# The output bias of a cross attention kernel as an accumulating matmul instead of an addition to the residual rows

## The chip, the cores and the metric

The kernel runs on one core of one Trainium2 chip. The metric is the device time of one execution in microseconds. Engines are named as the profile names them: PE is TensorE, PEld its weight loads, DVE VectorE, ACT ScalarE, POOL GpSimd, SP SyncE.

## The reference

Sixteen batches of 256 queries of width 256 attend to 77 keys each, in 16 heads of width 16. Inputs and outputs are float32.

```
Q = (x @ Wq.T + bq)   K = (ctx @ Wk.T + bk)   V = (ctx @ Wv.T + bv)      # split into 16 heads
attn = softmax(Q K^T / sqrt(16));   context = attn V
output = context @ W_o.T + b_o
x = output + query
return (x - mean(x)) / sqrt(var(x) + 1e-5) * ln_gamma + ln_beta
```

The value bias `bv` passes through the softmax unchanged (the weights of a row sum to one), so the kernel leaves it out of V and adds `bv @ W_o.T` to `b_o` once. That sum is the "output bias" here, a row of 256 numbers (`bo_sb`, held alike on all 128 partitions).

## The kernel before, in words

Every product is made of three matmuls on numbers split into a high part of reduced precision (float32r) and the low rest (`wo_h`, `wo_l`, `ctx_h`, `ctx_l`, `xT_h`, `xT_l` and so on), all accumulated in PSUM.

A setup (to about 33 us) loads and splits weights, projects keys and values for four batches at a time, and projects the first queries. On DVE `output_bias` (line 985) adds the projected value bias to `b_o`.

Then steps `s` = 0 to 18 follow, one batch of scores each, software pipelined over batches. `step` is written once for each engine, and the order of the calls in it is the order of the work; engines meet only at semaphores. In step `s`:

- PE (line 415) goes through five units `u`. In each it makes two score tiles (`score_tile`, 3 matmuls each, tile `ps_s`), and between them it does, by a table by hand: the scores whose maxima the next batch needs (`max_scores`, `ps_d`), the weighting of V with the exponentials (`weigh`, `ps_acc`, 20 small matmuls a call), the transposes of the context of batch s-1 (`turn_context`, L509) and, at the end of `u` = 4, the output projection of batch s-1 (`project_out`, line 513: for each of two row blocks `qt` six matmuls of 256 columns into one half of bank `ps_x[1]`). In even steps up to 12 it also projects the queries of two batches (`next_q`, 6 matmuls of 512 columns in each of `u` = 0 and `u` = 1); `next_q(0)` waits for `x_lo`, which is the split of the next x into `xT_h` (ACT) and `xT_l` (DVE). So steps come in pairs, an odd one in which x is split and an even one in which queries are projected. Steps 13 to 15 have no queries left.
- ACT makes two exponentials a unit, `p` (float32) and `p_h` (float16), and other conversions, `ctx_h` (L695) and `xT_h` among them.
- POOL (line 1038) subtracts, `p_l = p - p_h` (L1046), once a unit; `exponentials` may be only two units ahead of it. After unit 2 it adds beta to the result of batch s-3 (L1054). After unit 3 it adds the output bias to the x rows of batch s-1 in place (L1063, `x_biased`). At the end of the step it makes the reciprocal root of the variance (L1069, L1075).
- DVE (line 836) makes maxima (L854), normalises the context (L864, L871), makes `ctx_l`, adds projection and biased x rows (`residual`, line 883, writes `y`), takes statistics of it (L895), centres and scales with gamma (`centre`, L909, writes `result`), and in odd steps up to 11 splits x (`split_x` line 807, through the helper `lo`, L768). In step 15 alone the bias is added on DVE (`bias_x`, L880) instead of on POOL.
- SP loads the x rows of batch s in step s (line 327), two batches before `residual` reads them, and stores results.

After the last scores, step 16 does its projection in two halves, each for 128 of the 256 context columns.

Of the kernel before, what the change touches and what calls it, by code (L numbers as in the profile page):

```python
# [38 lines left out]
F32 = mybir.dt.float32  # L39
# [34 lines left out]
VROW = HALVES * VP * VW  # L74
LN_EPS = 1e-5
# [55 lines left out]
def cross_attention_kernel(nc, xT, x, cT, wqT, wkT, wvT, woT, bias_cols, bias_rows, ident,  # L131
                           minus_low, minus_high, out):
    ctx = ExitStack()
    with ctx:
# [3 lines left out]
        def sem(name):  # L138
            return ctx.enter_context(nc.semaphore(name))
# [23 lines left out]

        stats_all = sb("stats", [P, 2, QT, 6], F32)
# [54 lines left out]
        bo_done = sem("bo_done")  # L219
        pe_bo, pe_k, pe_v = sem("pe_bo"), sem("pe_k"), sem("pe_v")  # L220
# [9 lines left out]
        pe_o, x_biased, y_done = sem("pe_o"), sem("x_biased"), sem("y_done")  # L230
# [115 lines left out]
        def _(pe):  # L346
# [68 lines left out]
            def step(S, between={}):  # L415
# [97 lines left out]
                def project_out(*halves):  # L513

                    S.wait(pe, ctx_lo, 1, halves[-1] if s == B else 0)
                    if S.project_q:
                        S.wait(pe, q_lo_done, 1, 4)
                    else:
                        S.wait(pe, y_done, 1, -1)
                    if s == 1:  # L520
                        pe.wait_ge(w_lo, 4)
                    for qt in range(QT):
                        for k in halves:

                            ins = chunk(ps_x[1][:, qt * D:(qt + 1) * D],
                                        lambda a, k: (ctx_h, ctx_l)[a][:, k, qt * P:(qt + 1) * P],
                                        lambda b, k: (wo_h, wo_l)[b][:, k, :], k,
                                        k == 0 and (qt == 0 or len(halves) == HALVES))
                    if HALVES - 1 in halves:
                        ins.then_inc(pe_o, 1)  # L530
# [232 lines left out]
        def _(dve):  # L763
# [11 lines left out]
            v_.memset(maxima[:], 0.0).then_inc(cleared_m, 1)  # L775

# [59 lines left out]
            def step(S, between={}):  # L836
# [39 lines left out]
                def bias_x():  # L876

                    slot = (s - 1) % 2
                    S.wait(dve, ld_x[slot], 8, 8 - 8 * slot)
                    v_.tensor_tensor(x_rows[:, slot], x_rows[:, slot], bo_sb.unsqueeze(1).broadcast_to([P, QT, D]),  # L880
                                     ALU.add).then_inc(x_biased, 1)

                def residual():

                    if s == 2:
                        dve.wait_ge(v_low, V_TASKS)
                    S.wait(dve, pe_o, 1, -1)
                    S.wait(dve, x_biased, 1, -1)
                    if not last:
                        S.wait(dve, centred, QT, -2 * QT)  # L890
                    v_.tensor_tensor(y_s.rearrange("p t d -> p (t d)"), ps_x[1][:],
                                     x_rows[:, s % 2].rearrange("p t d -> p (t d)"), ALU.add).then_inc(y_done, 1)
# [71 lines left out]
                when(s == B - 1, (bias_x,))  # L964
# [20 lines left out]
            def output_bias():  # L985

                dve.wait_ge(ld_rows, 16)
                dve.wait_ge(pe_bo, 1)
                v_.tensor_tensor(bo_sb, ps_s[1][:, 0, :], bo_sb, ALU.add).then_inc(bo_done, 1)

# [14 lines left out]
        def _(pool):  # L1005
# [32 lines left out]
            def step(S):  # L1038
                s = S.first
                for u in range(UNITS):  # L1040
# [15 lines left out]
                    if u == 3 and S.output and s != B - 1:  # L1056

                        slot = (s - 1) % 2
                        xr = x_rows[:, slot]
                        S.wait(pool, ld_x[slot], 8, 8 - 8 * slot)  # L1060
                        if s == 1:
                            pool.wait_ge(bo_done, 1)
                        g_.tensor_tensor(xr, xr, bo_sb.unsqueeze(1).broadcast_to([P, QT, D]), ALU.add).then_inc(x_biased, 1)  # L1063
# [46 lines left out]
```

## Time and profile before

| | us |
|---|---|
| median of 3 runs | 227.6 (227.59, 227.6, 232.7) |
| the profiled execution, its own time | 227.75 |
| its span | 225.9 |

| engine | busy us | share |
|---|---|---|
| PE | 203.4 | 90% |
| PEld | 190.3 | 84% |
| POOL | 183.9 | 81% |
| DVE | 181.3 | 80% |
| ACT | 172.0 | 76% |

The span runs from the first to the last instruction of the profiled execution; 1.85 us of its own time lie around it. The duration of a matmul in the profile includes its way through the array, so matmuls in a row overlap: their cost in a stream is the distance between two starts, not the duration. The granted clock of PE is 9 or more tenths in all slices but the last.

### The profile page before, as it was taken

To read this page: it belongs to the slowest core of one execution; us is meant where nothing else is said; L and a number is where in the kernel's file an instruction comes from. 1 tells how busy PE (TensorE), PEld (TensorE's weight loads), DVE (VectorE), ACT (ScalarE), POOL (GpSimd) and SP (SyncE) were. 2 spreads that over 40 slices of the span, in tenths; PEclk is the share of its full clock that TensorE was granted. 3 is DMA by queue.
4 is the path that set the end of the run, shared out by engine and by line. 5 is a ranking of instruction groups with operands and counts; after the bars stand their busy time and mean duration, and the time that the engine had idled before them with its cause. 6 is when DMAs were issued, how large, how long until landed. Compare 5 with 4: busy or idle time off the path is not lost.

```text
span 225.9 us, 6883 instructions
## 1 busy us (share of the span) xinstructions
PE 203.4 (90%) x2740; PEld 190.3 (84%) x2740; DVE 181.3 (80%) x378; ACT 172.0 (76%) x313; POOL 183.9 (81%) x163
## 2 busy tenths in 40 slices
PE   0999999899999899989999899989998999999830
PEld 0997799799999789988999799969997999998720
DVE  5699977468778978987988888897889788885494
ACT  4589579778879769896889688968896887887530
POOL 9999464786388958997699869985999499999973
PEclk9999999999999999999999999999999999999995
DMA  6947321434721153115321432143124111211022
GB/s 204 328 79 208 63 55 52 149 99 154 201 65 46 49 147 98 51 52 138 94 59 49 128 70 90 52 124 80 50 72 80 46 49 49 78 65 49 0 96 93
DMA packets 24808, 20.96 MB, mean 93 GB/s; under 512 B 10554, under 2 KB 21953, under 8 KB 24776
## 3 DMA queue, kind: packets, MB, share of 16 engines
q1 hardware_dynamic: 23544, 19.26, 30.3%
q10 hardware_dynamic: 1232, 1.26, 1.9%
q8 instruction: 21, 0.34, 0.6%
q14 instruction: 11, 0.09, 0.1%
HBM read 11.32 MB, written 4.19 MB: 69 GB/s over the span
## 4 chain that ended last, share of the span: by engine, by line
POOL 35%; PE 29%; DVE 12%; issue 12%; ACT 8%; DMA 2%; POOLq 0%; DVEq 0%; ACTq 0%
POOL p_l L1046 22%; PE ps_x L348 12%; PE ps_s L348 8%; DVE xT_l L768 6%; PE ps_acc L348 5%; POOL result L1054 5%; POOL x_rows L1063 4%; POOL rs_y L1075 3%; PE ps_d L348 3%; ACT p_h L688 3%; DVE result L909 2%; DMA w_raw<-in_wkT 2%; ACT ctx_h L695 1%; POOL rs_v L1069 1%; DVE vrest L800 1%
## 5 line engine op out<-in xcount | busy, mean ns | idle before, releaser
L1046 POOL TENSOR_TENSOR p_l<-p,p_h 128x512 f16<-128x512 f32 x80 | 100.6, 1264 | 29.0 <-ACT p_h L688 28.1
L854 DVE TENSOR_REDUCE maxima<-ps_d 128x4 f32<-128x308 f32 x128 | 57.2, 465 | 12.0 <-PE ps_d L348 10.8
L687 ACT ACTIVATE p<-ps_s 128x512 f32<-128x512 f32 x80 | 47.5, 594 | 18.0 <-PE ps_s L348 16.9
L348 PE MATMUL ps_s<-q_low,kblk 128*128 128x256 f32 x192 | 47.5, 282 | 1.1 <-issue 1.0
L348 PE MATMUL ps_acc<-vblk,p_h 128*128 128x34 bf16 (+1 forms) x960 | 47.0, 182 | 0.5 <-POOL p_l L1046 0.4
L688 ACT ACTIVATE p_h<-ps_s 128x512 f16<-128x512 f32 x80 | 47.3, 591 | 0.0
L348 PEld LDWEIGHTS ps_acc<-vblk,p_h 128*128 128x128 f16 x960 | 42.6, 96 | 4.8 <-issue 1.9
L348 PE MATMUL ps_acc<-vblk,p_l 128*128 128x34 bf16 (+1 forms) x640 | 45.1, 181 | 0.0
L348 PE MATMUL ps_s<-q_lo,kblk 128*128 128x256 f32 x160 | 45.0, 281 | 0.0
L348 PE MATMUL ps_d<-kblk,q_low 128*128 128x308 f32 x128 | 41.6, 329 | 0.2 <-DVE maxima L854 0.2
L348 PEld LDWEIGHTS ps_acc<-vblk,p_l 128*128 128x128 f16 x640 | 38.7, 96 | 0.0
L348 PEld LDWEIGHTS ps_s<-q_low,kblk 128*128 128x128 f32 x192 | 35.5, 188 | 1.7 <-issue 1.1
L348 PE MATMUL ps_s<-q_high,kblk 128*128 128x256 f32 x128 | 33.1, 301 | 0.0
L348 PEld LDWEIGHTS ps_s<-q_lo,kblk 128*128 128x128 f32 x160 | 30.2, 189 | 0.1
L909 DVE SCALAR_TENSOR_TENSOR result<-y,meanvar,rows_sb 128x256 f32<-128x256 f32 x30 | 27.9, 968 | 0.1
L348 PEld LDWEIGHTS ps_d<-kblk,q_low 128*128 128x128 f32 x128 | 23.9, 188 | 2.3 <-DVE maxima L854 0.6
L348 PEld LDWEIGHTS ps_s<-q_high,kblk 128*128 128x128 f32 x128 | 23.0, 188 | 0.0
L1063 POOL TENSOR_TENSOR x_rows<-x_rows,rows_sb 128x512 f32<-128x512 f32 x15 | 21.7, 1445 | 0.0
L1054 POOL TENSOR_TENSOR result<-result,rows_sb 128x512 f32<-128x512 f32 x15 | 19.3, 1287 | 1.0 <-ACT result L729 1.0
L348 PE MATMUL ps_x<-wo_h,ctx_h 128*128 128x256 f32 x64 | 19.3, 301 | 0.9 <-DVE ctx_l L768 0.9
L768 DVE TENSOR_TENSOR ctx_l<-ps_x,ctx_h 128x512 fp32r<-128x512 f32 (+1 forms) x16 | 10.8, 674 | 11.0 <-ACT ctx_h L695 11.0
L647 ACT ACTIVATE q_low<-ps_x,cols_sb 128x512 fp32r<-128x512 f32 x16 | 11.0, 690 | 9.3 <-PE ps_x L348 8.4
(90 smaller groups left out, 458.8 us busy)
## 6 DMA issues: line engine op xcount, KB each, us to landing
xT_raw<-in_xT SPq DMA_DIRECT2D x8, 512.0 KB, 3.9
x_rows<-in_x SPq DMA_DIRECT2D x16, 256.0 KB, 2.9
out_dram<-result SPq DMA_DIRECT2D x15, 256.0 KB, 2.2
kblk<-kT SPq DMA_DIRECT2D x64, 38.5 KB, 2.3
c_raw<-in_cT ACTq DMA_DIRECT2D x4, 308.0 KB, 3.9
vblk<-vparts SPq DMA_DIRECT2D x4, 184.1 KB
rows_sb<-in_bias_rows SPq DMA_DIRECT2D x1, 384.0 KB, 6.4
kblk<-kblk SPq DMA_DIRECT2D x3, 96.0 KB, 2.4
```

What stands on the lines that cost most here:

```text
L348: return nc.tensor.matmul(o, w, m, start=start, stop=stop, skip_group_check=True)
L647: nc.scalar.activation(q_low[slot][:, f], ps_x[f][:], add, bias=bq_sb[:, f:f + 1])
L687: nc.scalar.activation(p32[:, n % P32SLOTS], ps_s[n % 2][:], ACT.Exp, scale=SCALE)
L688: nc.scalar.activation(p_h[:, n % PSLOTS], ps_s[n % 2][:], ACT.Exp, scale=SCALE).then_inc(exp16, 1)
L695: nc.scalar.activation(ctx_h[:, f:f + n], bank[:, at:at + n * SQ].rearrange("p (f q) -> p f q", q=SQ), copy).then_inc(ctx_hi, 1)
L768: return v_.tensor_tensor(out_, whole, hi.bitcast(F32), ALU.subtract)
L854: v_.tensor_reduce(maxima[:, t, h0:h0 + DMAX_HEADS], ps_d[((DMAX + 1) * (s + 1) + j) % 2][:, 0:DMAX_HEADS * SKV] .rearrange("p (h k) -> p ...
L909: v_.scalar_tensor_tensor(result[:, o, t], y_s[:, t], meanvar[:, t, 0:1], gamma_sb, ALU.subtract, ALU.mult).then_inc(centred, 1)
L1046: g_.tensor_tensor(p_l[:, n % PSLOTS], p32[:, n % P32SLOTS], p_h[:, n % PSLOTS], ALU.subtract).then_inc(rest16, 1)
L1054: g_.tensor_tensor(r, r, beta_sb.unsqueeze(1).broadcast_to([P, QT, D]), ALU.add).then_inc(result_done, 1)
L1063: g_.tensor_tensor(xr, xr, bo_sb.unsqueeze(1).broadcast_to([P, QT, D]), ALU.add).then_inc(x_biased, 1)
L1075: g_.tensor_tensor(rs_y[:, slot], rs_v[:, slot], minus_half[:], ALU.pow).then_inc(root_done, 1)
```

## The change

The output bias is no longer added to the x rows. It is split, once, into a high part in float32r (`bo_parts`, all rows) and the low rest, which is written over rows 32 to 63 of `bo_parts`. A 128 by 128 tile `pick` is zero but for ones in rows 0 and 32. So `pick` transposed times `bo_parts` is, in every output row, high part plus low rest of the bias. `project_out` issues this matmul (256 columns) once for each `qt`, ahead of the six of the projection, and it opens the accumulation. DVE's step 15 addition and POOL's additions are gone, and `residual` waits for the load of the x rows instead of for `x_biased`.

```
--- before.py
+++ after.py
@@ -72,6 +72,7 @@
 V_SPLIT = GROUP
 V_PARTS = ((0, V_SPLIT), (V_SPLIT, B))
 VROW = HALVES * VP * VW
+BO_LOW = 32
 LN_EPS = 1e-5
 SCALE = 1.0 / math.sqrt(DK)
 EXP_SHIFT = 10 * math.log(2.0)
@@ -161,6 +162,7 @@
         shift, warm = sb("shift", [P, 1], F32), sb("warm", [P, 1], F32)
         recip = sb("recip", [P, HALVES, QT, HH], F32)
 
+        bo_parts, pick = sb("bo_parts", [P, D], F32R), sb("pick", [P, P], F32R)
         stats_all = sb("stats", [P, 2, QT, 6], F32)
         meanvar_all = sb("meanvar", [P, 2, QT, 2], F32)
         rs_v, minus_half = sb("rs_v", [P, 2, QT], F32), sb("minus_half", [P, QT], F32)
@@ -217,6 +219,8 @@
         w_hi, w_lo = sem("w_hi"), sem("w_lo")
         c_hi, c_lo = sem("c_hi"), sem("c_lo")
         bo_done = sem("bo_done")
+        bo_hi, bo_split = sem("bo_hi"), sem("bo_split")
+        pick_cleared, pick_set = sem("pick_cleared"), sem("pick_set")
         pe_bo, pe_k, pe_v = sem("pe_bo"), sem("pe_k"), sem("pe_v")
         k_hi, k_lo = sem("k_hi"), sem("k_lo")
         v_hi, v_rest1, v_mid, v_low = sem("v_hi"), sem("v_rest1"), sem("v_mid"), sem("v_low")
@@ -227,7 +231,7 @@
         pe_s, exp16, rest16 = sem("pe_s"), sem("exp16"), sem("rest16")
         pe_e, rec_done, norm_done = sem("pe_e"), sem("rec_done"), sem("norm_done")
         pe_t, ctx_hi, ctx_lo = sem("pe_t"), sem("ctx_hi"), sem("ctx_lo")
-        pe_o, x_biased, y_done = sem("pe_o"), sem("x_biased"), sem("y_done")
+        pe_o, y_done = sem("pe_o"), sem("y_done")
         stats_done, var_done = sem("stats_done"), sem("var_done")
         half_set, eps_added, root_done = sem("half_set"), sem("eps_added"), sem("root_done")
         centred, scaled, result_done, finished = sem("centred"), sem("scaled"), sem("result_done"), sem("finished")
@@ -519,13 +523,16 @@
                         S.wait(pe, y_done, 1, -1)
                     if s == 1:
                         pe.wait_ge(w_lo, 4)
+                        pe.wait_ge(bo_split, 1)
+                        pe.wait_ge(pick_set, 2)
                     for qt in range(QT):
+                        if 0 in halves:
+                            mm(ps_x[1][:, qt * D:(qt + 1) * D], pick[:], bo_parts[:], qt == 0 or len(halves) == HALVES, False)
                         for k in halves:
 
                             ins = chunk(ps_x[1][:, qt * D:(qt + 1) * D],
                                         lambda a, k: (ctx_h, ctx_l)[a][:, k, qt * P:(qt + 1) * P],
-                                        lambda b, k: (wo_h, wo_l)[b][:, k, :], k,
-                                        k == 0 and (qt == 0 or len(halves) == HALVES))
+                                        lambda b, k: (wo_h, wo_l)[b][:, k, :], k, False)
                     if HALVES - 1 in halves:
                         ins.then_inc(pe_o, 1)
 
@@ -773,6 +780,10 @@
             v_.memset(shift[:], -EXP_SHIFT / SCALE).then_inc(shift_set, 1)
             v_.memset(kblk[:, 0].bitcast(F32), 0.0).then_inc(cleared_k[0], 1)
             v_.memset(maxima[:], 0.0).then_inc(cleared_m, 1)
+            v_.memset(pick[:].bitcast(F32), 0.0).then_inc(pick_cleared, 1)
+            dve.wait_ge(pick_cleared, 1)
+            v_.memset(pick[0:1].bitcast(F32), 1.0).then_inc(pick_set, 1)
+            v_.memset(pick[BO_LOW:BO_LOW + 1].bitcast(F32), 1.0).then_inc(pick_set, 1)
 
             def weight_lo(n):
                 w, (hi, low) = weights[n]
@@ -873,19 +884,12 @@
                                      recip[:, f].unsqueeze(3).broadcast_to([P, QT, HH, DK]),
                                      ALU.mult).then_inc(norm_done, 1)
 
-                def bias_x():
-
-                    slot = (s - 1) % 2
-                    S.wait(dve, ld_x[slot], 8, 8 - 8 * slot)
-                    v_.tensor_tensor(x_rows[:, slot], x_rows[:, slot], bo_sb.unsqueeze(1).broadcast_to([P, QT, D]),
-                                     ALU.add).then_inc(x_biased, 1)
-
                 def residual():
 
                     if s == 2:
                         dve.wait_ge(v_low, V_TASKS)
                     S.wait(dve, pe_o, 1, -1)
-                    S.wait(dve, x_biased, 1, -1)
+                    S.wait(dve, ld_x[s % 2], 8, -8 * (s % 2))
                     if not last:
                         S.wait(dve, centred, QT, -2 * QT)
                     v_.tensor_tensor(y_s.rearrange("p t d -> p (t d)"), ps_x[1][:],
@@ -961,7 +965,6 @@
                 when(s == B, (context_lo_part, 1))
                 when(S.norm, (statistics, 1))
                 when(S.output and s < B, (denominators, 1))
-                when(s == B - 1, (bias_x,))
                 if S.norm:
                     S.wait(dve, stats_done, QT, -QT)
                 when(S.maxima, (max_of, 4))
@@ -987,6 +990,11 @@
                 dve.wait_ge(ld_rows, 16)
                 dve.wait_ge(pe_bo, 1)
                 v_.tensor_tensor(bo_sb, ps_s[1][:, 0, :], bo_sb, ALU.add).then_inc(bo_done, 1)
+                dve.wait_ge(bo_done, 1)
+                v_.tensor_copy(bo_parts[:], bo_sb).then_inc(bo_hi, 1)
+                low = slice(BO_LOW, 2 * BO_LOW)
+                dve.wait_ge(bo_hi, 1)
+                lo(bo_parts[low], bo_sb[low], bo_parts[low]).then_inc(bo_split, 1)
 
             def split_second_x():
                 dve.wait_ge(x_hi, 2)
@@ -1053,14 +1061,6 @@
                         S.wait(pool, scaled, QT, -2 * QT)
                         g_.tensor_tensor(r, r, beta_sb.unsqueeze(1).broadcast_to([P, QT, D]),
                                          ALU.add).then_inc(result_done, 1)
-                    if u == 3 and S.output and s != B - 1:
-
-                        slot = (s - 1) % 2
-                        xr = x_rows[:, slot]
-                        S.wait(pool, ld_x[slot], 8, 8 - 8 * slot)
-                        if s == 1:
-                            pool.wait_ge(bo_done, 1)
-                        g_.tensor_tensor(xr, xr, bo_sb.unsqueeze(1).broadcast_to([P, QT, D]), ALU.add).then_inc(x_biased, 1)
 
                 if S.norm:
                     slot = s % 2
```

## Rows read from the trace of the kernel before

**Rows 1.** Page part 1: engine busy us (share of span) x instructions.

```profile
PE 203.4 (90%) x2740; PEld 190.3 (84%) x2740; DVE 181.3 (80%) x378; ACT 172.0 (76%) x313; POOL 183.9 (81%) x163
```

**Rows 2.** Page part 4: the chain that ended last, share by line.

```profile
POOL p_l L1046 22%; PE ps_x L348 12%; PE ps_s L348 8%; DVE xT_l L768 6%; PE ps_acc L348 5%; POOL result L1054 5%; POOL x_rows L1063 4%; POOL rs_y L1075 3%; PE ps_d L348 3%; ACT p_h L688 3%; DVE result L909 2%; DMA w_raw<-in_wkT 2%; ACT ctx_h L695 1%; POOL rs_v L1069 1%; DVE vrest L800 1%
```

**Rows 3.** Page part 5: cost group of the bias add on POOL.

```profile
L1063 POOL TENSOR_TENSOR x_rows<-x_rows,rows_sb 128x512 f32<-128x512 f32 x15 | 21.7, 1445 | 0.0
```

**Rows 4.** Windows over a step pair: us, busy per engine, clock, DMA.

```profile
103.50:127.00 23.50, 22.60 (x327) 21.21 (x326) 20.16 (x44) 19.23 (x36) 19.94 (x19) 1.00 0.29 82
```

**Rows 5.** Timeline, PE, steps 6 to 8: start us, duration us, instruction, [idle <-releaser].

```profile
111.63 0.36 PE L348 MATMUL ps_x<-wo_h,ctx_h 128*128 128x256 f32 x1
111.84 0.28 PE L348 MATMUL ps_x<-wo_l,ctx_h 128*128 128x256 f32 x1
...
113.13 0.28 PE L348 MATMUL ps_s<-q_low,kblk 128*128 128x256 f32 x1
...
122.97 0.28 PE L348 MATMUL ps_s<-q_low,kblk 128*128 128x256 f32 x1
...
123.83 0.30 PE L348 MATMUL ps_d<-kblk,q_low 128*128 128x308 f32 x1
125.03 0.50 PE L348 MATMUL ps_x<-xT_h,wq_h 128*128 128x512 f32 x1 [0.90 <-DVE xT_l L768]
125.37 0.40 PE L348 MATMUL ps_x<-xT_l,wq_h 128*128 128x512 f32 x1
125.61 0.40 PE L348 MATMUL ps_x<-xT_h,wq_l 128*128 128x512 f32 x1
```

**Rows 6.** Timeline, DVE, end of step 7, same columns.

```profile
120.31 0.69 DVE L768 TENSOR_TENSOR ctx_l<-ps_x,ctx_h 128x512 fp32r<-128x512 f32 x1 [0.70 <-ACT ctx_h L695]
120.92 1.82 DVE L909 SCALAR_TENSOR_TENSOR result<-y,meanvar,rows_sb 128x256 f32<-128x256 f32 x2
122.66 2.31 DVE L768 TENSOR_TENSOR xT_l<-xT_raw,xT_h 128x1024 fp32r<-128x1024 f32 x1
```

**Rows 7.** Timeline, POOL, end of step 7.

```profile
121.12 1.34 POOL L1046 TENSOR_TENSOR p_l<-p,p_h 128x512 f16<-128x512 f32 x1
122.42 1.47 POOL L1063 TENSOR_TENSOR x_rows<-x_rows,rows_sb 128x512 f32<-128x512 f32 x1
123.86 2.14 POOL L1046 TENSOR_TENSOR p_l<-p,p_h 128x512 f16<-128x512 f32 x1
```

**Rows 8.** By tile xT_l: count, duration ns min/median/max, first and last start.

```profile
L768 DVE TENSOR_TENSOR xT_l<-xT_raw,xT_h x8: 1224/2306/2312, 12.5 to 169.6; 128x1024 fp32r<-128x1024 f32 x8
```

**Rows 9.** Timeline, ACT, second exponential of step 7's last unit.

```profile
123.00 0.57 ACT L688 ACTIVATE p_h<-ps_s 128x512 f16<-128x512 f32 x1
```

**Rows 10.** Timeline, PE, first matmul of steps 13 and 14.

```profile
183.44 0.28 PE L348 MATMUL ps_s<-q_low,kblk 128*128 128x256 f32 x1
...
193.31 0.28 PE L348 MATMUL ps_s<-q_low,kblk 128*128 128x256 f32 x1
```

**Rows 11.** Timeline, DVE, before the first weights and around the bias sum.

```profile
3.51 0.11 DVE L775 MEMSET maxima<- 128x64 f32 x1
5.13 0.69 DVE L768 TENSOR_TENSOR wk_l<-w_raw,wk_h 128x512 fp32r<-128x512 f32 x1 [1.51 <-ACT wk_h L617]
...
31.79 0.41 DVE L989 TENSOR_TENSOR rows_sb<-ps_s,rows_sb 128x256 f32<-128x256 f32 x1
33.60 1.28 DVE L800 TENSOR_TENSOR vrest<-ps_acc,vparts 77x512 f32<-77x512 f32 x2 [1.40 <-ACT vparts L637]
```

**Rows 12.** Timeline, POOL, beside the bias sum.

```profile
31.22 2.79 POOL L1019 TENSOR_TENSOR vparts<-vrest,vparts 77x512 bf16<-77x512 f32 x2 [2.20 <-ACT vparts L642]
```

**Rows 13.** Timeline, PE, step 15 and the last output matmul.

```profile
208.91 0.24 PE L348 MATMUL ps_acc<-vblk,p_h 128*128 128x34 bf16 x3 [0.44 <-POOL p_l L1046]
...
217.14 0.28 PE L348 MATMUL ps_x<-wo_h,ctx_l 128*128 128x256 f32 x1
```

**Rows 14.** Timeline, DVE, the centring of the last batch but one.

```profile
217.06 1.46 DVE L909 SCALAR_TENSOR_TENSOR result<-y,meanvar,rows_sb 128x256 f32<-128x256 f32 x2
```

More of the change, by code:

```diff
@@ L74 @@
 VROW = HALVES * VP * VW
+BO_LOW = 32
 LN_EPS = 1e-5
@@ L162, in cross_attention_kernel @@
         recip = sb("recip", [P, HALVES, QT, HH], F32)
+        bo_parts, pick = sb("bo_parts", [P, D], F32R), sb("pick", [P, P], F32R)
         stats_all = sb("stats", [P, 2, QT, 6], F32)
@@ L219, in cross_attention_kernel @@
         bo_done = sem("bo_done")
+        bo_hi, bo_split = sem("bo_hi"), sem("bo_split")
+        pick_cleared, pick_set = sem("pick_cleared"), sem("pick_set")
         pe_bo, pe_k, pe_v = sem("pe_bo"), sem("pe_k"), sem("pe_v")
@@ L229, in cross_attention_kernel @@
         pe_t, ctx_hi, ctx_lo = sem("pe_t"), sem("ctx_hi"), sem("ctx_lo")
-        pe_o, x_biased, y_done = sem("pe_o"), sem("x_biased"), sem("y_done")
+        pe_o, y_done = sem("pe_o"), sem("y_done")
         stats_done, var_done = sem("stats_done"), sem("var_done")
@@ L521, in project_out @@
                         pe.wait_ge(w_lo, 4)
+                        pe.wait_ge(bo_split, 1)
+                        pe.wait_ge(pick_set, 2)
                     for qt in range(QT):
+                        if 0 in halves:
+                            mm(ps_x[1][:, qt * D:(qt + 1) * D], pick[:], bo_parts[:], qt == 0 or len(halves) == HALVES, False)
                         for k in halves:
@@ L526, in project_out @@
                                         lambda a, k: (ctx_h, ctx_l)[a][:, k, qt * P:(qt + 1) * P],
-                                        lambda b, k: (wo_h, wo_l)[b][:, k, :], k,
-                                        k == 0 and (qt == 0 or len(halves) == HALVES))
+                                        lambda b, k: (wo_h, wo_l)[b][:, k, :], k, False)
                     if HALVES - 1 in halves:
@@ L775, in _ @@
             v_.memset(maxima[:], 0.0).then_inc(cleared_m, 1)
+            v_.memset(pick[:].bitcast(F32), 0.0).then_inc(pick_cleared, 1)
+            dve.wait_ge(pick_cleared, 1)
+            v_.memset(pick[0:1].bitcast(F32), 1.0).then_inc(pick_set, 1)
+            v_.memset(pick[BO_LOW:BO_LOW + 1].bitcast(F32), 1.0).then_inc(pick_set, 1)
             def weight_lo(n):
@@ L874, in normalize @@
                                      ALU.mult).then_inc(norm_done, 1)
[L876 to L881, printed above, removed]
                 def residual():
@@ L887, in residual @@
                     S.wait(dve, pe_o, 1, -1)
-                    S.wait(dve, x_biased, 1, -1)
+                    S.wait(dve, ld_x[s % 2], 8, -8 * (s % 2))
                     if not last:
@@ L963, in step @@
                 when(S.output and s < B, (denominators, 1))
-                when(s == B - 1, (bias_x,))
                 if S.norm:
@@ L989, in output_bias @@
                 v_.tensor_tensor(bo_sb, ps_s[1][:, 0, :], bo_sb, ALU.add).then_inc(bo_done, 1)
+                dve.wait_ge(bo_done, 1)
+                v_.tensor_copy(bo_parts[:], bo_sb).then_inc(bo_hi, 1)
+                low = slice(BO_LOW, 2 * BO_LOW)
+                dve.wait_ge(bo_hi, 1)
+                lo(bo_parts[low], bo_sb[low], bo_parts[low]).then_inc(bo_split, 1)
             def split_second_x():
@@ L1055, in step @@
                                          ALU.add).then_inc(result_done, 1)
[L1056 to L1063, printed above, removed]
                 if S.norm:
```

## The prediction

> **What bounds the kernel now.** I first read the busy shares: PE leads with 90% of the span, but its busy time overlaps itself, so the share doesn't say that it is the bound [rows 1]. The chain that ended last puts 22% on POOL's `p_l` and 4% on the bias addition that the change removes [rows 2]; the cost groups say that this addition comes 15 times at 1.445 us, 21.7 us in all [rows 3]. Read alone, the chain promises a large gain. So I went to the timelines of one pair of steps (103.5 to 127 us; the pairs of steps 3 to 12 repeat it), in which PE is busy 22.60 of 23.50 us, POOL 19.94 and DVE 20.16 [rows 4].
>
> PE's starts show what is really bound. In odd step 7 its first score matmul starts at 113.13 and that of the next step at 122.97, 9.84 us later, and between them a matmul follows on a matmul [rows 5]. Steps 13 and 14, which split no x and project no queries, are 9.87 us apart [rows 10]. PE has no slack in such a step. POOL's work for it comes to nearly the same length, so POOL turns up on the chain, but as a tie.
>
> In the even step PE does wait. From 122.97 to 123.83 seven starts follow at 0.12 us each; the next, the first of `next_q(0)`, was due at about 123.97 and comes at 125.03, released by `xT_l` [rows 5]. That is 1.06 us, and the second comes 0.34 us behind it against 0.24 for the third, 0.1 more. I count 1.1 us for each of the even steps 4, 6, 8, 10 and 12, the five in which this wait stands.
>
> Why is `xT_l` late? DVE comes to it at 122.66, and it lasts 2.31 us [rows 6]. The same instruction takes 1.224 us at its fastest and 2.306 in the median [rows 8]. Beside it POOL runs the bias addition from 122.42 for 1.47 us, and then a `p_l` of 2.14 us from 123.86 [rows 7]. So `xT_l` got nowhere until 123.86, took its 1.1 us to 124.97, and `p_l` stood still in that time. POOL and DVE shut each other out for a whole instruction here. The bias addition thus sits just where it delays the operand that PE waits for.
>
> **The change, part by part.**
>
> *Two more matmuls for each `project_out`.* In the projection of step 6, eleven distances lie between the starts at 111.84 and 113.13, 0.117 us each [rows 5]. The new ones have the same shape and type. The dearer first one after the small matmuls (0.21 to the next start) is paid by whichever comes first. Bounds: 0.117 as the spacing, 0.21 if each paid the change of kind; the first is nearest, since both sit among their like. For steps 1 to 14, in which PE runs without slack, 14 x 2 x 0.117 = +3.3 us, all on the path. The new matmuls stand behind PE's waits for `ctx_lo` and `y_done`, which are unchanged; behind them wait the next scores and the `residual` of the next step.
>
> Here a page gives another price. The Trainium skill, "TensorE: Matmul & The Clock Gate", section "Back-to-back issue gap", states measured spacings of 81 ns at 128 columns and 131 ns at 512 for streams of weight load and matmul; an estimate halfway in columns from those figures is about 98 ns, by which this term would be 2.7 us instead of 3.3. The rows here show more, and I use the rows.
>
> *POOL's addition goes (15 times), so does DVE's in step 15.* The 21.7 us themselves are cover, not path, by the odd steps above. What counts is the hole it leaves. In step 7 POOL's `p_l` of unit 3 starts at 121.12 and ends at 122.46 [rows 7]; the next one needs the exponential that starts at 123.00 and ends at 123.57 [rows 9]. So POOL idles from 122.46 to about 123.6, DVE starts `xT_l` at 122.66 and needs 1.2 us: done at about 123.85. PE wants it at 123.97 plus 0.24 for the new matmuls = 124.2. The wait is gone with 0.35 us to spare: 5 x -1.1 = -5.5 us. What comes before `xT_l` on DVE (`ctx_l` at 120.31, centring from 120.92 [rows 6]) hangs on ACT and on PE's transposes, and moves with PE. Next to be late is nothing until PE itself: with the wait gone a pair takes 2 x 9.84 + 2.8 (12 matmuls of 512 columns at 0.24 [rows 5]) + 4 x 0.117, about 23.0 us, against 20.2 busy on DVE and 19.9 - 2.9 = 17 on POOL [rows 3, 4]. Bounds: -5.5 (all) and 0 (below).
>
> *Setup.* Clearing `pick` is a fill of 128 columns and two of one row, with two waits: a fill of 64 columns took 0.11 us and 1.5 us of idle time lie behind it [rows 11], so nothing. The split of the bias comes after the sum at 31.79 (0.41 us). DVE then idles 1.40 us until 33.60 [rows 11], and a copy and a subtraction of 256 columns at 0.41 each would fit. But both read SBUF alone, and POOL is at work from 31.22 for 2.79 us, to 34.01 [rows 12]. By the shutting out seen above, each may have to wait for a POOL instruction to end. If the copy waits for the first of its two (about 32.7) and the subtraction for the second, set back by the copy (about 34.4), DVE comes to the work of 33.60 at 34.8. Bounds 0 and +1.2 us; maxima that PE needs in step 0 stand behind it, and DVE has idle time to catch up, so I take the middle, +0.6.
>
> *The end.* In step 15 PE waited 0.44 us for a `p_l` [rows 13], late because POOL had carried additions in step 14 and DVE's in step 15 held it up once more. Both go. Bounds 0 and -0.44; other waits of the exponentials' chain will show in its place, so I count -0.3, against which stand +0.2 for this step's two new matmuls. The two of step 16 are hidden: the last output matmul starts at 217.14 and ends at 217.42, while DVE is centring from 217.06 for 1.46 us [rows 13, 14] before it can read the bank. Sum -0.1.
>
> *The new wait of `residual` on the load* is for data asked for two steps earlier, so nothing. SP's queue is untouched.
>
> Sum: +3.3 - 5.5 + 0.6 - 0.1 = -1.7 us, against the profiled execution's own 227.75 (span 225.9 and 1.85 around it): 226.05. The median of the runs, 227.6, stands 0.15 below; so 226.0.
>
> **Rivals.**
>
> *The wait for `xT_l` stays (slower).* Place: the same five even steps. If DVE's way to `xT_l` (context, centring, which POOL's beta addition and `p_l` also block) slips by more than the 0.35 us to spare, the wait returns, and from 1.1 + 0.35 us of slip on nothing is gained. Price: +3.3 + 0.6 - 0.1 = +3.8, so 231.4. Against it: that part of DVE's work ran at its place beside the same POOL instructions before. Chance 0.10.
>
> *POOL takes the port first (slower).* If `p_l` of unit 4 starts before `xT_l`, that is if DVE arrives after 123.6 instead of at 122.66, `xT_l` waits 1.17 us for it and ends at about 126.0, 1.8 us after PE wants it. Price against before: 5 x (1.8 - 1.1) + 3.8 = +7.3, so 235. The time of 1.0 us between the two speaks against it. Chance 0.03. The rule that stands beside this is in the Trainium skill, "SBUF — State Buffer", section "SBUF: two separate sides": VectorE with two SBUF inputs and GpSimd share a port pair as an exclusive lock, and who starts first keeps it for the whole instruction. The trace agrees: `xT_l` 2.31 beside 1.22 us.
>
> *The new matmuls fall into gaps (faster).* If the chain is right that POOL paces the steps and PE only looks full, PE's stream has room once POOL is faster, and the 3.3 us cost nothing: 226.0 - 3.3 = 222.7. For it speaks the tie on the chain [rows 2]; against it, that PE's 9.84 us hold no start without its neighbour, and that of PE's 0.90 us without work in the pair the one wait for `xT_l` takes all [rows 4, 5]. Chance 0.07.
>
> *The change does not free what it says (in between).* The wait for `xT_l` is only halved, because another POOL instruction moves into the hole, and the setup costs its upper end: 226.0 + 5 x 0.55 + 0.6 = 229.3. Chance 0.10.
>
> **How the numbers follow.** The forecast, 226.0, has 0.70; its own range is 224.9 (setup hidden, cheap matmuls) to 227.6 (setup 1.2, a fifth of the wait kept). A measurement of this kernel can tell about 2% from no change, which is below 223.0 and above 232.2. The range 224.0 to 229.0 holds the forecast's whole band and most of the mixed case, and leaves out the slower rivals and the faster one. Faster by over 2%: 0.05, most of the case with gaps, whose time lies just under 223.0. Slower by over 2%: 0.04, the port case and the tail of the first rival. Within 2%: 0.91.
>
> **What would show it.** In the profile after: `xT_l` near 1.2 us in odd steps with POOL idle before its unit 4 `p_l`, and that `p_l` near 1.2 instead of 2.14; no wait of PE for `xT_l`; 14 PE matmul starts where 12 were, an odd step of 10.08 and a pair near 23.0 us; DVE's bias split ending near 34 or later, with the maxima behind it shifted; POOL near 162 us busy. It is wrong if the pair stays near 23.9 with the wait in it, or if an odd step stays at 9.84, which would mean that PE was not bound there.

## The result, and the profile after

Many executions of any version, the kernel before included, take 2 to 5 us more, in the setup, so medians mix the two, and comparisons here go by the ratio of the undisturbed executions to those of the kernel before on the same chip, by the fastest ones, and by the lengths of the steps, which are the same in both.

| | median us | fastest us | profiled execution | its span |
|---|---|---|---|---|
| before | 230.15 (6 runs; 227.6 in the three shown ahead) | 227.57 | 227.75 | 225.9 |
| after | 227.25 (6 runs) | 224.84 | 225.38 | 223.4 |

The ratio after to before is 0.989 (0.987 to 0.991): 2.5 us faster, under the 2% that a measurement of this kernel tells from no change. Predicted were 226.0 (224.0 to 229.0) and "within 2%". The forecast's case came true; two of its small terms did not come out as argued.

Page of the kernel after, part 1 (busy us, share, instructions), then part 4 (chain by line), then the cost group of `p_l` in part 5 (busy, mean ns | idle before it, released by).

```profile
PE 206.4 (92%) x2772; PEld 194.8 (87%) x2772; DVE 177.7 (80%) x382; ACT 170.8 (76%) x313; POOL 158.6 (71%) x148
```

```profile
PE ps_s L352 25%; PE ps_x L352 21%; PE ps_acc L352 18%; PE ps_d L352 9%; POOL p_l L1054 3%; PE ps_x L513 3%; DMA w_raw<-in_wkT 2%; POOL result L1062 1%; PE ps_d L448 1%; POOL rs_y L1075 1%; DVE xT_l L775 1%; DVE vrest L811 1%; DVE maxima L865 1%; DVE q_lo L778 1%; ACT vparts L649 1%
```

```profile
L1054 POOL TENSOR_TENSOR p_l<-p,p_h 128x512 f16<-128x512 f32 x80 | 95.7, 1201 | 50.0 <-ACT p_h L695 49.8
```

POOL lost 25 us of work: 21.7 us of additions [rows 3], and 4.9 us of `p_l`, which had taken 100.6 us and is held up less now. The chain, which had put 22% on `p_l` [rows 2], puts 3% on it, and PE's share of the chain rose from 29% to 76%. The span fell by 2.5 us only. A chain that changes owner so completely for 1% of the time was a tie before.

The window from the first score matmul of step 6 to that of step 8, against [rows 4]:

```profile
100.14:122.89 22.75, 22.75 (x330) 21.60 (x329) 19.20 (x44) 19.00 (x36) 16.20 (x16) 1.00 0.31 85
```

PE is now busy for all of it, POOL for 16.2 us. The PE timeline across the change of step, against [rows 5]:

```profile
121.16 0.36 PE L352 MATMUL ps_x<-bo_parts,pick 128*128 128x256 f32 x1
121.36 0.29 PE L352 MATMUL ps_x<-wo_h,ctx_h 128*128 128x256 f32 x1
121.48 0.28 PE L352 MATMUL ps_x<-wo_l,ctx_h 128*128 128x256 f32 x1
...
121.95 0.28 PE L352 MATMUL ps_x<-wo_h,ctx_l 128*128 128x256 f32 x1
122.07 0.28 PE L352 MATMUL ps_x<-bo_parts,pick 128*128 128x256 f32 x1
122.19 0.28 PE L352 MATMUL ps_x<-wo_h,ctx_h 128*128 128x256 f32 x1
...
122.89 0.28 PE L352 MATMUL ps_s<-q_low,kblk 128*128 128x256 f32 x1
...
123.75 0.30 PE L352 MATMUL ps_d<-kblk,q_low 128*128 128x308 f32 x1
123.89 0.39 PE L352 MATMUL ps_x<-xT_h,wq_h 128*128 128x512 f32 x1
124.12 0.39 PE L352 MATMUL ps_x<-xT_l,wq_h 128*128 128x512 f32 x1
```

A new matmul costs one start distance, 0.12 us (122.07 to 122.19). The first one takes 0.20 us, as the first after the small matmuls did before (0.21), as argued. The first matmul on the new queries now starts 0.14 us behind its neighbour instead of 1.20 [rows 5]. The other side of that, on DVE and then POOL, against [rows 6, 7, 8]:

```profile
120.45 1.88 DVE L913 SCALAR_TENSOR_TENSOR result<-y,meanvar,rows_sb 128x256 f32<-128x256 f32 x2
122.26 1.21 DVE L775 TENSOR_TENSOR xT_l<-xT_raw,xT_h 128x1024 fp32r<-128x1024 f32 x1
```

```profile
120.71 1.34 POOL L1054 TENSOR_TENSOR p_l<-p,p_h 128x512 f16<-128x512 f32 x1
123.25 1.25 POOL L1054 TENSOR_TENSOR p_l<-p,p_h 128x512 f16<-128x512 f32 x1 [1.20 <-ACT p_h L695]
```

```profile
L775 DVE TENSOR_TENSOR xT_l<-xT_raw,xT_h x8: 1210/1213/2125, 13.2 to 167.8; 128x1024 fp32r<-128x1024 f32 x8
```

`xT_l` starts in POOL's hole, which lasts from 122.05 to 123.25, and takes 1.21 us. It ends at 123.47, so the next `p_l` starts 0.22 us before it is done, and takes 1.25 us. (The `xT_l` of 2.12 us is in the setup, at 23.12.)

**Where the 2.5 us came from.** The first score matmul of a step marks its start. Lengths in us:

| | before | after |
|---|---|---|
| step 0 starts | 33.12 | 33.72 |
| steps 0 and 1 | 20.72 | 20.88 |
| an odd step (3 to 13), and step 14 | 9.85 | 10.08 |
| step 2 (no wait for `xT_l`) | 12.45 | 12.69 |
| an even step, 4 to 12 | 13.57 | 12.68 |
| step 15 starts | 203.16 | 201.25 |
| from there to the end of the span | 22.74 | 22.15 |

Each step pays 0.235, and five even steps get back 1.13 each. The start is 0.60 later, steps 0 to 14 are 2.51 shorter, the end 0.59 shorter: -2.5.

### The profile page after: what moved, and what is told of

Its sections match the earlier page's. It is cut to its first block, busy times and chain, and to the rows that moved or that the text cites. A ratio compares the mean times of both kernels' runs of the same rounds, so it can differ in the third digit from the quotient of the medians.

```text
span 223.4 us, 6936 instructions
## 1 busy us (share of the span) xinstructions
PE 206.4 (92%) x2772; PEld 194.8 (87%) x2772; DVE 177.7 (80%) x382; ACT 170.8 (76%) x313; POOL 158.6 (71%) x148
## 3 DMA queue, kind: packets, MB, share of 16 engines
q10 hardware_dynamic: 1232, 1.26, 1.9%
## 4 chain that ended last, share of the span: by engine, by line
PE 76%; issue 6%; POOL 6%; DVE 5%; ACT 3%; DMA 2%; POOLq 0%; DVEq 0%; ACTq 0%
PE ps_s L352 25%; PE ps_x L352 21%; PE ps_acc L352 18%; PE ps_d L352 9%; POOL p_l L1054 3%; PE ps_x L513 3%; DMA w_raw<-in_wkT 2%; POOL result L1062 1%; PE ps_d L448 1%; POOL rs_y L1075 1%; DVE xT_l L775 1%; DVE vrest L811 1%; DVE maxima L865 1%; DVE q_lo L778 1%; ACT vparts L649 1%
## 5 line engine op out<-in xcount | busy, mean ns | idle before, releaser
L1054 POOL TENSOR_TENSOR p_l<-p,p_h 128x512 f16<-128x512 f32 x80 | 95.7, 1201 | 50.0 <-ACT p_h L695 49.8
L352 PE MATMUL ps_x<-wo_h,ctx_h 128*128 128x256 f32 x64 | 17.9, 280 | 0.0
L352 PE MATMUL ps_x<-wo_h,ctx_l 128*128 128x256 f32 x64 | 17.9, 279 | 0.0
L352 PE MATMUL ps_x<-wo_l,ctx_h 128*128 128x256 f32 x64 | 17.8, 279 | 0.0
```

What stands on the lines that cost most here:

```text
L352: return nc.tensor.matmul(o, w, m, start=start, stop=stop, skip_group_check=True)
L1054: g_.tensor_tensor(p_l[:, n % PSLOTS], p32[:, n % P32SLOTS], p_h[:, n % PSLOTS], ALU.subtract).then_inc(rest16, 1)
```

## The experiments

Lines on PE's waits are from the timeline: start, duration, instruction, [idle before <- what ended it]. The edits are excerpts: `...` stands for what is left out, and so are the semaphores of the added instructions and the waits on them.

**1. `relief_only`: the additions gone, nothing in their place.** The kernel leaves the output bias out.

```
 for qt in range(QT):
-    if 0 in halves:
-        mm(ps_x[1][...], pick[:], bo_parts[:], ...)
     ...                                # the first matmul of the projection opens the accumulation again
```

> The changed kernel without the two matmuls in the output projection and still without the additions on GpSimd and VectorE, so the output bias is left out. Theory A (TensorE's own stream sets every step; the addition cost time only because it kept VectorE's xT_l from starting, five times, and because of two additions late in the run): odd steps stay at 9.85 us as before, even steps fall from 13.57 to about 12.43, the end gains 0.8; against before 5 x 1.13 + 0.8 = 6.5 us less, about 221.1 where before has 227.6. Theory B (GpSimd's load paces the steps, as the chain of before reads): odd steps fall below 9.85, up to 1.4 us each, and the time is 219 or less.

Measured: ratio 0.973 (0.968 to 0.979), fastest 221.72. Odd steps 9.85, even ones 12.46, no wait of PE for `xT_l`. Relieving POOL of 1.45 us in every step did not shorten an odd step by a hundredth; its chain share was no bound. So the relief alone is worth 5.9 us, and the matmuls take 3.1 of them back.

**2. `matmuls_only`: the additions back (POOL's, and DVE's in step 15), and the matmuls kept** (with `pick` all zero, so that the bias counts once).

```
-            v_.memset(pick[0:1].bitcast(F32), 1.0)...
+            v_.memset(pick[0:1].bitcast(F32), 0.0)...
             ...
+                    if u == 3 and S.output and s != B - 1:
+                        g_.tensor_tensor(xr, xr, bo_sb..., ALU.add).then_inc(x_biased, 1)
```

> The changed kernel with GpSimd's and VectorE's additions of the bias put back; the tile pick is all zero, so the two matmuls add nothing. Theory A: odd steps 10.08 (9.85 + 2 x 0.117); in the even steps the longer projection of the odd step before lets TensorE arrive 0.24 later at the same late xT_l, so its wait shrinks from 1.1 to 0.9 and the even step stays at 13.6. In all 9 x 0.235 + 0.2 at the end = +2.3 us, about 229.9. Theory B (gaps in TensorE's stream take the matmuls in, GpSimd paces): odd steps stay 9.85 and the time 227.6 to 228.

Measured: ratio 1.009 (1.007 to 1.012), fastest 229.59. Odd steps 10.08, but even steps 13.52, no longer than before. PE in step 8:

```profile
129.56 0.30 PE L352 MATMUL ps_d<-kblk,q_low 128*128 128x308 f32 x1
130.44 0.50 PE L352 MATMUL ps_x<-xT_h,wq_h 128*128 128x512 f32 x1 [0.58 <-DVE xT_l L775]
```

The wait is 0.58 instead of 0.90: the matmuls delay PE, `xT_l` comes when it came before, and the wait shrinks by what they cost. So the two effects do not simply add: matmuls alone cost 2.0 us (229.59 against 227.57), relief alone gives 5.9, and both together give 2.7 instead of the 3.9 of their sum. The 1.2 between them is 5 x 0.235: alone, the matmuls hide in the five waits that the relief takes away.

**3. `hole_add`, `even_add`, `hole_memset`: after, with six extra POOL operations on scratch.** One addition of the same shape, in odd steps 1 to 11 (where the bias addition stood) or in even steps 2 to 12; or, in the odd ones, three fills of 128x512.

```
+                    if u == 3 and s % 2 == 1 and s <= 11:      # even_add: s % 2 == 0 and 2 <= s <= 12
+                        g_.tensor_tensor(scratch[:], gamma_sb..., beta_sb..., ALU.add).then_inc(extra, 1)
                         # hole_memset: three times g_.memset(scratch[:], 0.0)
```

> The changed kernel with an addition of the same size (gamma + beta into a tile that nobody reads) on GpSimd after unit 3 of the odd steps 1 to 11 only, the place where the bias addition stood. Theory A: xT_l takes 2.3 us again instead of 1.2, TensorE waits for it 0.85 us in the even steps 4 to 12, even steps 13.5 instead of 12.67, about 4.4 us slower than the changed kernel: 229.2 against 224.9. Theory B (only GpSimd's total load matters, of which there is now slack): under 1 us slower, and the same as even_add.

> The same addition as in hole_add, also six times, but after unit 3 of the even steps 2 to 12. Theory A: no xT_l beside it, so even steps stay 12.67, xT_l 1.2 us, and the time is that of the changed kernel, 224.9 within 0.4. Theory B: as slow as hole_add.

> The changed kernel with three fills of 128x512 (about 1.4 us in all, they write but do not read) on GpSimd where hole_add has its addition. Theory A1 (what holds VectorE's two-input instruction back is GpSimd reading the same memory, as in the Trainium skill, page SBUF — State Buffer, section SBUF: two separate sides; the row at 12.5 us, 1.22 us beside a fill, points to it): xT_l 1.2 us, even steps 12.67, the time of the changed kernel, 224.9. Theory A2 (any GpSimd instruction holds it back): xT_l about 2.3 us, even steps 13.5, about 229.

| | fastest us | even step | PE's wait for `xT_l` | `xT_l` median |
|---|---|---|---|---|
| hole_add, ratio 1.005 (1.002 to 1.008) | 228.99 | 13.52 | 0.57 to 0.60, five times | 2.310 |
| even_add, fastest of 4 executions, no ratio | 224.88 | 12.68 | none | 1.214 |
| hole_memset, fastest of 4 executions, no ratio | 224.72 | 12.68 | none | 1.215 |

The same instruction, as often, costs 4.1 us in one place and nothing in the other; the five even steps, 0.84 us longer each, say the same without leaning on a single fastest execution. That settles place against load. Timelines of POOL and DVE at the end of a step 7, first with the addition:

```profile
128.32 1.48 POOL L1068 TENSOR_TENSOR scratch<-rows_sb 128x512 f32<-128x512 f32 x1
129.75 2.15 POOL L1055 TENSOR_TENSOR p_l<-p,p_h 128x512 f16<-128x512 f32 x1
```

```profile
128.56 2.32 DVE L776 TENSOR_TENSOR xT_l<-xT_raw,xT_h 128x1024 fp32r<-128x1024 f32 x1
```

then with the fills:

```profile
126.65 1.69 POOL L1070 MEMSET scratch<- 128x512 f32 x3
128.31 1.17 POOL L1055 TENSOR_TENSOR p_l<-p,p_h 128x512 f16<-128x512 f32 x1
```

```profile
126.91 1.21 DVE L776 TENSOR_TENSOR xT_l<-xT_raw,xT_h 128x1024 fp32r<-128x1024 f32 x1
```

With the addition `xT_l` starts 0.24 us after it, stands still until 129.80, and then holds up `p_l` in turn (2.15 us). Beside fills that last longer (1.69 us) it runs at full speed: a POOL that is busy does no harm, one that reads SBUF does. The Trainium skill, "SBUF — State Buffer", section "SBUF: two separate sides", makes this very exception, that an operation of VectorE with two SBUF inputs conflicts only with a GpSimd operation that reads SBUF; the trace agrees, with 1.215 against 2.310 us.

**4. `moved`: before, with the additions of steps 3 to 13 in even steps.** There are no new matmuls. In the even steps 2 to 12 POOL adds the bias to batch s after unit 1 and to batch s-1 after unit 3, so the first of the two waits for a load that is issued in the same step. Steps 1 and 14 stay as they were.

```
+                        if u == 3 and (s % 2 == 0 or s == 1):
+                            todo.append(s - 1)
+                        if u == 1 and s % 2 == 0 and 2 <= s <= 12:
+                            todo.append(s)
                         ...                # for each in todo: wait for its load, add the bias
```

> The kernel before, without any of the change's matmuls; only the places of GpSimd's additions differ: in the odd steps 3 to 13 there is none, and the even steps 2 to 12 make two, that of batch s-1 after unit 3 as before and that of batch s after unit 1. Theory A: xT_l finds the port free (1.2 us), TensorE no longer waits for it, even steps 12.44 (13.57 - 1.13), odd steps 9.85: 5.65 us less than before, about 222.0 where before has 227.6, and some 3 us less than the changed kernel. Rival: GpSimd's second addition waits for the x rows or holds up the unit 2 subtraction, exponentials fall behind in the even steps, and half or more of the gain is lost, 225 or more.

Measured: ratio 1.049 (1.041 to 1.056), fastest 238.47 where about 222.0 was expected: a plain miss by 16.5 us. `xT_l` did fall to 1.21 us. But the rows of batch s are loaded in step s itself, and SP issues them late. Timelines of SP's queue, POOL and PE about the unit 1 of step 8:

```profile
136.87 0.37 SPq L316 DMA_DIRECT2D xT_raw<-in_xT  x1
137.28 5.12 SPq L274 DMA_DIRECT2D kblk<-kT  x8
142.45 1.49 SPq L327 DMA_DIRECT2D x_rows<-in_x  x1
```

```profile
140.94 1.17 POOL L1046 TENSOR_TENSOR p_l<-p,p_h 128x512 f16<-128x512 f32 x1 [0.86 <-ACT p_h L688]
146.34 1.45 POOL L1067 TENSOR_TENSOR x_rows<-x_rows,rows_sb 128x512 f32<-128x512 f32 x1 [4.24 <-DMA x_rows<-in_x]
147.75 1.33 POOL L1046 TENSOR_TENSOR p_l<-p,p_h 128x512 f16<-128x512 f32 x1
```

POOL waits 4.24 us for a transfer that stands on SP behind eight transfers of key blocks, and `p_l`, which PE needs, stands behind that addition. PE waited 1.55 to 3.53 us for `p_l` in five even steps, 2 to 10. Soon after three of these waits (3.53, 1.82 and 1.72 us, in steps 2, 6 and 10) its clock fell for some 3 us; after the other two (1.55 and 2.50 us) the granted clock stayed at 1.00. Three windows, columns as in [rows 4], around the wait of step 6 and behind it:

```profile
121.00:124.10 3.10, 1.28 (x27) 1.23 (x27) 2.36 (x3) 2.44 (x4) 3.10 (x3) 1.00 0.00 0
124.40:127.30 2.90, 2.90 (x15) 2.90 (x15) 0.76 (x2) 0.12 (x1) 2.90 (x3) 0.50 0.26 90
127.60:130.00 2.40, 2.40 (x52) 2.33 (x51) 2.40 (x7) 2.23 (x6) 2.23 (x5) 1.00 0.13 23
```

PE was busy for 1.28 of 3.10 us, and then ran 2.9 us at a granted 0.50, which is 1.2 GHz: its 15 starts there are 0.21 us apart and more, where they were 0.12 just before. Why the wait of 2.50 us was not followed by such a fall, no run shows. This run does not speak against the theory on `xT_l`; it shows what a step past a queue costs.

**5. `moved2`: before, with the addition one unit later in the odd steps.**

```
-                    if u == 3 and S.output and s != B - 1:
+                    if u == (4 if s % 2 and s <= 11 else 3) and S.output and s != B - 1:
```

> The kernel before without the change's matmuls; one thing differs: in the odd steps 1 to 11 GpSimd makes the bias addition after unit 4's p_l instead of after unit 3's. Nothing waits for a load there (in the kernel moved, the x rows of the even batch landed 10.3 us after the start of its step, behind eight other loads of SyncE's queue). Theory A: at the old place GpSimd is idle and xT_l takes 1.2 us; the addition then runs at the start of the even step, in which GpSimd has slack. Even steps 12.45 to 12.75 (up to 0.3 lost where residual waits for the addition), odd steps 9.85, 221.9 to 223.5 where before has 227.6. Rival: the late addition holds up p_l of unit 0 or the residual so far that the even steps stay at 13.2 or more, 226 or more.

Measured: ratio 0.992 (0.989 to 0.995), fastest 225.98; odd steps 9.85, even ones 13.07 to 13.20. `xT_l` is free (1.21 us), as expected, but the addition now ends late and the next consumer shows. DVE, then PE, in step 8:

```profile
130.18 0.69 DVE L891 TENSOR_TENSOR y<-ps_x,x_rows 128x512 f32<-128x512 f32 x1 [1.16 <-issue]
```

```profile
130.93 0.50 PE L348 MATMUL ps_x<-xT_h,wq_h 128*128 128x512 f32 x1 [0.43 <-DVE y L891]
```

`residual` waits for the biased rows (POOL's addition runs from 128.80 to 130.09), and PE for the bank that `y` empties. I had allowed 0.3 us a step for it and it was 0.7, so the 221.9 to 223.5 us expected were missed, and the time is the rival's 226. One line of order buys 1.6 us, 1.1 less than the change. In the change itself this cannot happen, since `residual` waits for a load only.

**6. The end: `late_dve_add`, `late_pool_add`, `late_both`.** After, with an addition on scratch on DVE in step 15, on POOL in step 14, or both (DVE's waiting for POOL's). I measure from the first score matmul of step 15 to the first matmul of its output projection: 8.13 us before, 7.29 after.

```
+                    if u == 3 and s == B - 2:      # late_pool_add, late_both (POOL)
+                        g_.tensor_tensor(scratch[:], gamma_sb..., beta_sb..., ALU.add).then_inc(extra, 1)
                 ...
+                if s == B - 1:                     # late_dve_add, late_both (DVE)
+                    v_.tensor_tensor(scratch[:], gamma_sb..., beta_sb..., ALU.add).then_inc(extra, 1)
```

> The changed kernel with an addition of the same size on VectorE at the place of the removed one in step 15 (gamma + beta into a tile that nobody reads). Theory A: it holds up GpSimd's p_l of unit 0 by 0.4 us, the exponential of unit 2 follows, and the stretch from the first score matmul of step 15 to the first matmul of its output projection grows from 7.29 to about 7.7 us (before: 8.13, the rest being GpSimd's addition in step 14). Rival: it fits into VectorE's idle time and the stretch stays 7.3.

> The changed kernel with one addition of the removed size on GpSimd after unit 3 of step 14. In the changed kernel 7.29 us lie between the first score matmul of step 15 and the first matmul of its output projection, in the kernel before 8.13. Theory A (GpSimd's addition in step 14 starts p_l of unit 0 some 0.4 us later, and the exponential of unit 2 with it): 7.7. Rival (it is all the VectorE addition): 7.3.

> As late_pool_add, and an addition on VectorE in step 15 at the place of the removed one. Theory A: both delays add up, 8.1 us in that stretch. Rival: the VectorE addition is hidden behind the other, 7.7.

| | stretch, us | whole |
|---|---|---|
| late_dve_add | 7.73 | ratio 0.987 (0.984 to 0.989), fastest 225.26 |
| late_pool_add | 7.49 | 225.15, one run |
| late_both | 8.03 | 227.24, one run, whose step 0 began 0.85 us later than in the profile after |
| for comparison: matmuls_only, relief_only | 8.04, 7.52 | |

Both additions give back 0.74 of the 0.84 us. POOL's alone gives back 0.20, half of the 0.4 that I expected: its `p_l` of unit 0 starts 2.77 us into step 15 (203.48) where it starts 2.57 us into it in the profile after (203.82). For DVE's alone the size was as expected, 0.44, but how it does it I had wrong. DVE, then POOL:

```profile
207.88 1.44 DVE L970 TENSOR_TENSOR scratch<-rows_sb 128x512 f32<-128x512 f32 x1
209.24 0.23 DVE L906 BATCH_NORM_AGGREGATE meanvar<-stats 128x2 f32<-128x6 f32 x2
209.40 0.39 DVE L883 TENSOR_TENSOR ctx_n<-ps_acc,recip 128x256 f32<-128x256 f32 x1
```

```profile
207.61 2.73 POOL L1058 TENSOR_TENSOR p_l<-p,p_h 128x512 f16<-128x512 f32 x2
```

Here `p_l` came first and it was DVE's addition that stood still, 1.44 us instead of 0.63; PE waited 0.65 us for `ctx_n`. The same two in `late_both`, DVE and then POOL:

```profile
204.99 0.63 DVE L971 TENSOR_TENSOR scratch<-rows_sb 128x512 f32<-128x512 f32 x1
```

```profile
204.93 5.24 POOL L1059 TENSOR_TENSOR p_l<-p,p_h 128x512 f16<-128x512 f32 x4
```

The starts, 0.06 us apart, don't tell who had the port, the durations do: the addition ran at full speed, the four `p_l` took 5.24 us instead of the 4.70 of the profile after, and PE waited 0.43 us for `p_l`, the wait of [rows 13].

**7. `hybrid`: each batch by the cheaper way.** After, but for the batches projected in even steps 2 to 12, where `even_add` was free: POOL adds the bias there, and those six projections do without the two matmuls.

```
+                        by_pool = s % 2 == 0 and 2 <= s <= 12
+                        if 0 in halves and not by_pool:
                             mm(ps_x[1][...], pick[:], bo_parts[:], ...)
                     ...                    # POOL, after unit u:
+                    if u == 3 and s % 2 == 0 and 2 <= s <= 12:
+                        g_.tensor_tensor(xr, xr, bo_sb..., ALU.add).then_inc(x_biased, 1)
```

> The changed kernel, but for the six odd batches 1 to 11 the bias is again added on GpSimd after unit 3 of the even steps 2 to 12 (where even_add showed an addition to cost nothing), and their projections go without the two matmuls. All other batches keep the matmuls. Theory A: TensorE's stream is 6 x 0.235 = 1.4 us shorter (even steps 12.43 instead of 12.67), xT_l stays at 1.2 us, so 223.5 where the changed kernel has 224.9 and before 227.6. Rival: the additions on GpSimd in even steps hold up something in the odd ones now that these are the longer part, and nothing is gained, 224.9 or more.

> The changed kernel once more, beside hybrid and before on the same chip: 224.9, a ratio to before of 0.988 to 0.989. Its steps as in the first profile (12.67 even, 10.08 odd); the time to the first score matmul (33.7 us in the first profile, 33.1 before) may differ from run to run, with the moment at which TensorE's granted clock rises in the setup. If that lateness belongs to the change, it stands at 33.7 again in a profile with the early clock.

Measured: `hybrid` ratio 0.981 (0.975 to 0.986), fastest 223.45, even steps 12.44, odd 10.08, no wait for `xT_l`. The change once more beside it (`after_again`): 0.985 (0.979 to 0.992), fastest 224.89, steps as in the first profile. The intervals overlap, but the steps do not: six of them are 0.24 shorter, which is 1.4 us, and the fastest runs differ by 1.4. Of all versions with the whole computation it is the best. Its lead over the change rests on steps and fastest runs, not on separate intervals. What `after_again` was to show of the start of step 0 it did not: its profile fell on one of the longer executions, with step 0 at 38.76.

## Why the prediction was right, point by point

**Two more matmuls, +3.3.** Right in mechanism and size. Step 2, step 14 and all odd steps grew by 0.235 (2 x 0.117), and `relief_only` takes the same 0.235 away again. The other price weighed in the prediction, the estimate of 98 ns from the Trainium skill, "TensorE: Matmul & The Clock Gate", section "Back-to-back issue gap", is not borne out: the trace has 117 to 118 ns for these matmuls. (256 columns lie a third of the way from 128 to 512, not halfway; 98 ns is the value at a third.) The rival in which they fall into gaps is out: its condition, that POOL paces an odd step, would have shortened the odd steps of `relief_only`.

**The wait for `xT_l`, -5.5.** Right: an even step is 0.89 shorter though it holds the 0.235, so 1.13 of wait went, five times: -5.6. That the addition's place did it, and not POOL's load, is shown by `hole_add` against `even_add`; that it works through the exclusion of two SBUF readers, by `hole_memset`; that it works without matmuls too, by `relief_only` and, on the kernel before, by `moved2`. The 0.35 us to spare were there: `xT_l` ends at 123.47 and PE starts on the queries at 123.89. A pair of steps takes 22.75 us, near the 23.0 of the prediction. The rivals "wait stays", "port first" and "does not free what it says" had no case in any profile with the hole left open or filled without reading.

**Setup, +0.6.** The step that failed in its reasoning. The profile after does start step 0 by 0.60 later, but the bias split has no part in it. DVE, after:

```profile
32.38 0.41 DVE L992 TENSOR_TENSOR rows_sb<-ps_s,rows_sb 128x256 f32<-128x256 f32 x1
32.82 0.82 DVE L994 CAST bo_parts<-rows_sb 128x256 fp32r<-128x256 f32 x1
33.67 1.26 DVE L775 TENSOR_TENSOR bo_parts<-rows_sb,bo_parts 32x256 fp32r<-32x256 f32 x1
34.96 1.28 DVE L811 TENSOR_TENSOR vrest<-ps_acc,vparts 77x512 f32<-77x512 f32 x2
36.16 1.94 DVE L865 TENSOR_REDUCE maxima<-ps_d 128x4 f32<-128x308 f32 x4
```

The blocking came as feared: copy and subtraction took 0.82 and 1.26 us, and `vrest` starts at 34.96 instead of 33.60 [rows 11]. But DVE's four maxima in a row show it catching up, and steps 0 and 1 grew by 0.16 in all, less than two new matmuls. `relief_only`, with the split and without the matmuls, has 20.65 for the two steps where the kernel before has 20.72. The price is 0, the lower bound, where I took the middle. The 0.60 arose before 13 us. Timeline of PE after, in the value projection:

```profile
11.15 0.41 PE L352 MATMUL ps_acc<-wv_h,c_l 128*77 128x256 f32 x1
11.36 0.41 PE L352 MATMUL ps_acc<-wv_h,c_h 128*77 128x256 f32 x1
11.58 0.32 PE L352 MATMUL ps_acc<-wv_l,c_h 128*77 128x256 f32 x1
11.74 0.28 PE L352 MATMUL ps_acc<-wv_h,c_l 128*77 128x256 f32 x1
11.85 0.28 PE L352 MATMUL ps_acc<-wv_h,c_h 128*77 128x256 f32 x1
```

The starts come 0.21 apart and then 0.12; in the profile before the same turn comes at 9.67. PE made its first matmul 0.26 us earlier than in the profile before and was 0.77 behind it after the turn; its shorter wait for DVE's `q_lo`, which ends at 21.91 (0.15 us, before 0.31), left 0.60. `late_pool_add`, whose setup is that of the change, turns at 9.89 and starts step 0 at 33.10. `relief_only`, with the split in it too, turns at 9.09 and starts at 33.13, as the kernel before does (33.12), because it then waits longer for `q_lo` (0.56 us). `late_both`, with the same setup again, starts at 34.57 although it turns first of all, at 8.64: PE waits 1.96 us for `q_lo` until 22.43 and then runs 3.5 us at a granted clock of 0.53. So this start varies with one and the same code, in more than one way, and no run shows a part of the change in it. What makes the turn come early or late stays open.

**The end, -0.1.** Mis-sized: -0.59. It is made of -0.84 in step 15, +0.47 for four new matmuls in the projections of steps 15 and 16, and -0.22 behind the last output matmul (8.76 and 8.54 us). That -0.22 gives back what the two matmuls of step 16 cost on PE: they are hidden behind DVE's centring, as argued. Wrong was the -0.3, and its bound of -0.44 too, since step 15 gave 0.84. I read it from PE's wait of 0.44 [rows 13]; but once the additions go, step 15 is paced by exponentials, `p_l` and context and no longer by PE, so it also swallows the 0.24 by which the new matmuls of step 14 shift its start. `relief_only` and the change say so: from the start of step 14 to the first matmul of step 15's projection it is 17.37 us in both, with the two matmuls of step 14 and without.

**The residual's new wait, nothing.** No wait for it in any of the profiles of the change.

**The sum.** Against the profiled pair: matmuls +3.2 (13 steps at 0.235, and 0.16 for steps 0 and 1), waits -5.65, the late turn of PE's spacing +0.6, end -0.6: -2.45, against -1.7 predicted and -2.4 to -2.5 measured. Most of the difference is the end. The 0.6 that I had for the setup was matched in size by something else, which is luck; the fastest execution after, 224.84, is 0.54 below the profiled one.

## What to carry to other kernels

Before a chain's share is believed, look at the distances between starts on the engine with the densest stream: if no start lacks its neighbour, that engine sets the step, and relief elsewhere is worth only the waits it ends. Ask then which instruction stands beside the late operand on an engine that shares its port; moving it by one place may be worth as much as removing it, and it must be followed to its next consumer and past every queue. And when a change both removes a wait and lengthens the stream, cost both together: a longer stream shortens the wait by itself, so the parts measured alone do not add up.

## What the runs showed of the hardware that was not expected

- A copy on DVE from SBUF to SBUF with one input (float32 to float32r, 128x256) took 0.82 us while POOL ran `vparts` (2.83 us for two, from 31.82). That is twice the 0.41 us of the addition of the same width just ahead of it, which reads PSUM; so one-input copies seem to be shut out too. It took 0.81 to 0.82 us in all eleven profiles that hold the split, always beside `vparts`, so no run takes it apart.
- PE's starts in the setup turned from 0.21 to 0.12 us apart at 9.7 us in one execution and at 11.7 in the other, while the granted clock in the windows there reads 1.00 in both. Where the clock fell after a wait, as three times in `moved`, the same distance of 0.21 stands beside a granted 0.50.
- A difference of some tenths of a microsecond in arrival decides which engine stands still, and with it which wait PE shows: the same addition on DVE gave a wait for `ctx_n` in one run and for `p_l` in the other. So the effects of two edits on such a stretch are not to be added.
